# Rotary half-swap by transfers, aggregated statistics and a new order on every engine

**Trace summary.** How to read it: one execution, slowest core, us unless ns; L and a number is a source line. 1 busy time by engine, 2 the same in 40 slices (tenths; PEclk the granted TensorE clock), 3 DMA queues, 4 the chain that set the end, 5 groups by cost and what they waited for, 6 DMA issues and landing times.

```text
span 1013.4 us, 20273 instructions
## 1 busy us (share of the span) xinstructions
PE 894.4 (88%) x7236; PEld 696.7 (69%) x7236; DVE 759.8 (75%) x2303; ACT 509.9 (50%) x1018; POOL 537.1 (53%) x777
## 2 busy tenths in 40 slices
PE   4764756799999999999999999999999898898995
PEld 2433444487777878787878777787878577687885
DVE  3456766788898989898888989898887869374442
ACT  2444433545555656556464655565554545344332
POOL 1123360447383838375664748383737475566444
PEclk9988857699999999999999999999999999999998
DMA  8201000000000000000000000000000000000000
GB/s 238 76 1 37 1 1 1 2 1 2 1 2 12 1 12 1 12 1 12 1 12 1 3 11 2 11 1 12 2 12 1 11 2 11 1 11 1 11 11 21
DMA packets 15572, 14.28 MB, mean 14 GB/s; under 512 B 1392, under 2 KB 13168, under 8 KB 15344
## 3 DMA queue, kind: packets, MB, share of 16 engines
q1 hardware_dynamic: 15472, 12.99, 4.4%
HBM read 8.80 MB, written 4.19 MB: 13 GB/s over the span
## 4 chain that ended last, share of the span: by engine, by line
PE 59%; DVE 13%; POOL 11%; issue 8%; ACT 8%; DMA 1%; POOLq 0%; SPq 0%; ACTq 0%; DVEq 0%
PE bank L912 10%; PE bank L889 4%; POOL wstage L952 3%; PE bank L894 3%; PE bank L896 3%; PE bank L895 3%; PE bank L891 3%; PE bank L890 3%; PE bank L236 3%; PE bank L314 3%; PE bank L318 3%; ACT kphi L497 2%; DVE gu L940 2%; PE bank L384 2%; PE bank L703 2%
## 5 line engine op out<-in xcount | busy, mean ns | idle before, releaser
L952 POOL TENSOR_TENSOR wstage<-gu,cw 128x512 f32<-128x512 f32 x176 | 224.9, 1282 | 228.7 <-DVE gu L940 228.4
L912 PEld LDWEIGHTS bank<-wd_sb,wstage 128*128 128x128 f32 (+1 forms) x1792 | 228.2, 192 | 36.3 <-POOL wstage L952 21.1
L912 PE MATMUL bank<-wd_sb,wstage 128*128 128x128 f32 (+1 forms) x1792 | 239.2, 278 | 7.4 <-POOL wstage L952 7.2
L925 ACT ACTIVATE sil<-bank 128x512 f32<-128x512 f32 (+1 forms) x224 | 132.3, 592 | 194.3 <-PE bank L891 191.6
L940 DVE TENSOR_TENSOR gu<-bank,sil 128x512 f32<-128x512 f32 x176 | 121.2, 689 | 111.2 <-PE bank L896 73.3
L889 PE MATMUL bank<-xh,wg_lo 128*128 128x512 f32 (+1 forms) x224 | 118.5, 529 | 0.0
L894 PE MATMUL bank<-xh,wu_lo 128*128 128x512 f32 (+1 forms) x224 | 89.1, 398 | 8.7 <-ACT sil L925 8.7
L895 PE MATMUL bank<-xl,wu_hi 128*128 128x512 f32 (+1 forms) x224 | 88.8, 397 | 0.0
L896 PE MATMUL bank<-xh,wu_hi 128*128 128x512 f32 (+1 forms) x224 | 88.7, 396 | 0.0
L891 PE MATMUL bank<-xh,wg_hi 128*128 128x512 f32 (+1 forms) x224 | 88.6, 396 | 0.0
L890 PE MATMUL bank<-xl,wg_hi 128*128 128x512 f32 (+1 forms) x224 | 88.6, 395 | 0.0
(11 more groups left out here) (220 smaller groups left out, 1982.0 us busy)
## 6 DMA issues: line engine op xcount, KB each, us to landing
out<-xres SPq DMA_DIRECT2D x16, 256.0 KB, 2.3
cst<-consts SPq DMA_DIRECT2D x1, 1024.0 KB, 7.8
wstage<-wg SPq DMA_DIRECT2D x1, 880.0 KB, 5.1
wstage<-wu SPq DMA_DIRECT2D x1, 880.0 KB, 4.4
wd_sb<-wd SPq DMA_DIRECT2D x1, 832.0 KB, 7.2
xres<-x SPq DMA_DIRECT2D x2, 256.0 KB, 4.4
wqkv_sb<-wqkv SPq DMA_DIRECT2D x1, 320.0 KB, 5.2
cst<-consts SPq DMA_DIRECT2D x1, 102.0 KB, 2.7
```

What stands on the lines that cost most here:

```text
L912: ins = pe.matmul(banks[4][:, i * P:(i + 1) * P], src[:, i * P:(i + 1) * P], wd_sb[0:m, j, :], start=(k == 0 and i == 0), stop=True, skip_ ...
L925: act.activation(sil[0:m, k % 2, :], banks[gate_bank(k)][0:m, :], ACT.Silu).then_inc(x_sil, 1)
L952: pool.tensor_tensor(gc[:, k % 3, :], gu[:, j % 2, :], cw[:, par, :], ALU.mult).then_inc(x_gc, 1)
```

**Timings so far.**

| what | before |
|---|---|
| time, median of 3 runs | 1018.77 us (1015.07 to 1019.63) |
| profiled execution: its time, and its span | 1015.23 us, 1013.4 us |
| PE busy | 894.4 us (88%) |
| DVE busy | 759.8 us (75%) |
| ACT busy | 509.9 us (50%) |
| POOL busy | 537.1 us (53%) |

**Reference program.**

```python
def apply_rope(q, k):                      # on tokens 1..L-1; token 0 is left alone
    t1, t2 = ts[..., 0::2], ts[..., 1::2]
    re = t1 * cos - t2 * sin
    im = t1 * sin + t2 * cos
    rs = stack([re, im], axis=-1).reshape(ts.shape)
...
def _layernorm(x, axis=-1, eps=1e-05):
    m, v = mean(x), var(x)
    return (x - m) / sqrt(v + eps)
...
x = x + _layernorm(attention(_layernorm(x)))       # q, k, v = split(x @ w_qkv.T); rope; features; out @ w_out.T
x = x + _layernorm(mix(_layernorm(x)))             # sigmoid(xr Wr) * (relu(xk Wk)^2 Wv)
x = x + _layernorm(recurrence(_layernorm(x)))      # h = lam h + bu; y = H Wc + u Dp
x = x + _layernorm(experts(_layernorm(x)))         # sum_e w_e (silu(x Wg_e) * (x Wu_e)) Wd_e, and the shared one
```

**Change tried.** The rotary turn needs each channel's partner. Before, the weights held a second copy of the q and k columns with neighbours exchanged, and a second product made the exchanged channels. Now there is one product each for q and k; ScalarE copies it from PSUM to SBUF, and two transfers on SP's queue, one for even and one for odd partitions, write the exchanged copy; VectorE multiplies from SBUF. The five small operations that joined the two halves of the statistics become four aggregations, and mean and variance are used as they come. Most loads of weights are issued by ScalarE instead of SP, behind the first constants. Each engine's order is new: fill and drain are written out operation by operation (the fill now has most of the experts of block 0), and the steady step is ordered anew, with the last four down products of a block in the next step.

```diff
         def aggregate(dve, stats, m, par, seen, done, b):
-            dve.wait_ge(seen, 4 * b + 1)
-            s = stats[:, par, :, :]
-            dve.tensor_tensor(m[:, par, :, 2], s[:, :, 1], s[:, :, 4], ALU.subtract).then_inc(seen, 1)
-            dve.tensor_tensor(m[:, par, :, 3], s[:, :, 2], s[:, :, 5], ALU.add)
-            dve.tensor_tensor(m[:, par, :, 0], s[:, :, 1], s[:, :, 4], ALU.add)
-            dve.wait_ge(seen, 4 * b + 2)
-            dve.scalar_tensor_tensor(out=m[:, par, :, 4], in0=m[:, par, :, 2], scalar=D / 4.0,
-                                     in1=m[:, par, :, 2], op0=ALU.mult, op1=ALU.mult).then_inc(seen, 2)
-            dve.wait_ge(seen, 4 * b + 4)
-            dve.tensor_tensor(m[:, par, :, 1], m[:, par, :, 3], m[:, par, :, 4], ALU.add).then_inc(done, 1)
+            dve.wait_ge(seen, b + 1)
+            for i in range(TPB):
+                ins = dve.bn_aggr(m[:, par, i, :], stats[:, par, i, :])
+            ins.then_inc(done, 1)
...
         def a_products_pe(pe, b, n):
-            m = 2 - 2 * n
-            plain, swapped = a_banks(b)[1 + n]
+            m = 1 - n
+            k = a_banks(b)[1 + n]
             after(pe, A.xt, b + 1)
...
-            pe.matmul(banks[plain][:, :], wqkv_sb[:, m * D:(m + 1) * D], xta[:, :],
+            pe.matmul(banks[k][:, :], wqkv_sb[:, m * D:(m + 1) * D], xta[:, :],
                       start=True, stop=True).then_inc(a_q, 1)
-            emptied[plain] = (a_rot, 4 * b + 2 * n + 1)
-            bank_pe(pe, swapped)
-            pe.matmul(banks[swapped][:, :], wqkv_sb[:, (m + 1) * D:(m + 2) * D], xta[:, :],
-                      start=True, stop=True).then_inc(a_qs, 1)
-            emptied[swapped] = (a_rot, 4 * b + 2 * n + 2)
+            emptied[k] = ((a_raw, 2 * b + n + 1),)
...
         def a_cat_dve(dve, b, n):
...
-            dve.wait_ge(a_q, 2 * b + n + 1)
+            dve.wait_ge(a_raw, 2 * b + n + 1)
             after(dve, a_catr, 2 * b + n)
-            plain, swapped = a_banks(b)[1 + n]
-            dve.tensor_tensor(rot[:, 0, :], banks[plain][:, :], cst[:, C_COS + pos:C_COS + pos + TB],
+            dve.tensor_tensor(rot[:, :], linear(b, n), cst[:, C_COS + pos:C_COS + pos + TB],
                               ALU.mult).then_inc(a_rot, 1)
-            dve.wait_ge(a_qs, 2 * b + n + 1)
-            dve.tensor_tensor(rot[:, 1, :], banks[swapped][:, :], cst[:, C_SIN + pos:C_SIN + pos + TB],
+            dve.wait_ge(a_swap[n], 2 * 16 * (b + 1))
+            dve.tensor_tensor(swapped[:, n, :], swapped[:, n, :], cst[:, C_SIN + pos:C_SIN + pos + TB],
                               ALU.mult).then_inc(a_rot, 1)
...
+        def linear(b, n):
+            return q_lin[:, b % 2, :] if n else k_lin[:, :]
+
+        def a_raw_act(act, b, n):
+            act.wait_ge(a_q, 2 * b + n + 1)
...
+            act.activation(linear(b, n), banks[a_banks(b)[1 + n]][:, :], ACT.Copy).then_inc(a_raw, 1)
+
+        def a_swap_sp(sp, b, n):
+            sp.wait_ge(a_raw, 2 * b + n + 1)
+            after(sp, a_catr, 2 * b + n - 1)
+            sp.dma_start(swapped[0:P:2, n, :], linear(b, n)[1:P:2, :]).then_inc(a_swap[n], 16)
+            sp.dma_start(swapped[1:P:2, n, :], linear(b, n)[0:P:2, :]).then_inc(a_swap[n], 16)
...
-        def together(eng, fill, steady, drain):
+        def together(fill, steady, drain):
-            for i in range(-LF, 0):
-                fill(i)
-            for i in range(0, NB - LQ):
+            fill()
+            for i in range(12):
                 steady(i)
-            for i in range(NB - LQ, NB + 1):
-                drain(i)
+            drain()
...
         def _(act):
+            act.wait_ge(l_consts, 32)
+            act.dma_start(wout_sb[:, :], wout).then_inc(l_attn, 16)
+            load_x(act, 2, NB, l_x[2])
...
+            act.dma_start(wstage[:, :], wg).then_inc(l_gate, 16)
...
             def steady(i):                                       # VectorE
+                if has(i + 5):
+                    stats(dve, nya, i + 5, lambda i: ya[:, i * P:(i + 1) * P], A.ybn, A.ymv, a_yc)
+                if has(i + 7):
+                    a_cat_dve(dve, i + 7, 0)
+                if has(i + 3):
+                    c_y_dve(dve, i + 3)
...
+                if has(i + 7):
+                    a_cat_dve(dve, i + 7, 1)
+                if has(i + 1):
+                    x_chunk_dve(dve, i + 1, 13)
```

More of the change, by code:

```diff
@@ L139, in bank_pe @@
         def bank_pe(pe, k):
-            if k in emptied:
-                after(pe, emptied[k][0], emptied[k][1])
+            for s, n in emptied.get(k, ()):
+                after(pe, s, n)
         def blocks(n):
@@ L216, in normalise @@
             after(dve, ph.tr, b)
+            if ph is C:
+                after(dve, c_ud, b)
             for i in range(TPB):
@@ L463, in a_divide_dve @@
             dve.wait_ge(a_od, NG * (b + 1))
-            after(dve, b_xk, blocks(b - LQ + LB + 1))
+            for s, n in used_dx:
+                after(dve, s, n)
+            used_dx[:] = [(a_on, b + 1)]
             dve.reciprocal(den[:, :], banks[0][:, :]).then_inc(a_den, 1)
@@ L571, in b_mix_dve @@
             after(dve, b_xk, b)
-            after(dve, a_on, blocks(b - LB + LQ))
+            for s, n in used_dx:
+                after(dve, s, n)
+            used_dx[:] = [(b_xk, b + 1)]
             dve.tensor_tensor(dx[:, :], xs[:, par, 1:TB + 1], xs[:, par, 0:TB], ALU.subtract).then_inc(b_dx, 1)
@@ L998, in _, with load_up, store @@
             sp.dma_start(scl_sb[:, :], scl).then_inc(l_attn, 16)
[L999 to L1012, removed]
+            load_x(sp, 1, 2, l_x[1])
+            def load_up():
+                sp.wait_ge(s_wsplit, 2)
+                sp.dma_start(wstage[:, :], wu).then_inc(l_up, 16)
+            def store(b):
                 sp.wait_ge(X.xa, b + 1)
@@ L1015, in _, with fill, steady, drain @@
                              blk(xres, b).rearrange("p (t d) -> p t d", t=TPB)).then_inc(s_out, 16)
+            def fill():
+                a_swap_sp(sp, 0, 0)
+                a_swap_sp(sp, 0, 1)
+                a_swap_sp(sp, 1, 0)
+                a_swap_sp(sp, 1, 1)
+                a_swap_sp(sp, 2, 0)
+                a_swap_sp(sp, 2, 1)
+                a_swap_sp(sp, 3, 0)
+                a_swap_sp(sp, 3, 1)
+                load_up()
+                a_swap_sp(sp, 4, 0)
+                a_swap_sp(sp, 4, 1)
+                a_swap_sp(sp, 5, 0)
+                a_swap_sp(sp, 5, 1)
+            def steady(i):
+                if has(i + 6):
+                    a_swap_sp(sp, i + 6, 0)
+                if has(i - 2):
+                    store(i - 2)
+                if has(i + 6):
+                    a_swap_sp(sp, i + 6, 1)
+            def drain():
+                store(10)
+                store(11)
+                store(12)
+                store(13)
+                store(14)
+                store(15)
+            together(fill, steady, drain)
             sp.wait_ge(s_out, 16 * NB)
@@ L1152, in _ @@
+            together(fill, steady, drain)
         @block.scalar
         def _(act):
+            act.wait_ge(l_consts, 32)
+            act.dma_start(wout_sb[:, :], wout).then_inc(l_attn, 16)
+            load_x(act, 2, NB, l_x[2])
+            for dst, src in ((wr_sb, wr), (wk_sb, wk), (wv_sb, wv), (mu_sb, mu)):
+                act.dma_start(dst[:, :], src).then_inc(l_mix, 16)
+            for dst, src in ((wlb_sb, wlb), (bl_sb, bl), (wc_sb, wc), (dp_sb, dp), (gate_sb, gate)):
+                act.dma_start(dst[:, :], src).then_inc(l_rec, 16)
@@ L1534, in _, with fill @@
-            together(pe, fill, steady, drain)
+            def fill():
+                a_front_pe(pe, 0)
+                a_products_pe(pe, 0, 0)
+                sorf_map()
+                a_values_pe(pe, 0)
+                a_products_pe(pe, 0, 1)
+                a_keys_pe(pe, 0)
+                a_front_pe(pe, 1)
+                a_products_pe(pe, 1, 0)
+                a_state_pe(pe, 0)
+                a_front_pe(pe, 2)
+                a_products_pe(pe, 1, 1)
+                a_values_pe(pe, 1)
+                a_keys_pe(pe, 1)
+                a_state_pe(pe, 1)
+                a_query_pe(pe, 0)
+                a_values_pe(pe, 2)
+                a_turn_pe(pe, 1)
+                a_products_pe(pe, 2, 0)
+                a_outputs_pe(pe, 0)
+                a_products_pe(pe, 2, 1)
+                a_front_pe(pe, 3)
+                a_out_pe(pe, 0)
+                a_keys_pe(pe, 2)
+                a_state_pe(pe, 2)
+                a_query_pe(pe, 1)
+                b_front_pe(pe, 0)
+                a_products_pe(pe, 3, 0)
+                a_outputs_pe(pe, 1)
+                b_key_pe(pe, 0)
+                a_values_pe(pe, 3)
+                a_out_pe(pe, 1)
+                b_in_pe(pe, 0)
+                b_value_pe(pe, 0)
+                a_products_pe(pe, 3, 1)
+                a_keys_pe(pe, 3)
+                a_front_pe(pe, 4)
+                a_query_pe(pe, 2)
```

(182 more changed lines are left out.)

1465 lines of the change are left out of this document (777 added, 688 removed).

**Estimate beforehand.** The prediction took the matrix engine to bound the steady part and latency the fill. Savings of 19 us (products), 28 us (fill) and 10 us (drain) sum to 57 us, giving about 961 us, range 925 to 995.

**Outcome.** Faster: a run takes 8.4% less time than it did.

The kernel after the change took 932.01 us (median of four runs) against 1016.98 us, a ratio of 0.9159 with a 95% interval of 0.9125 to 0.9193. The three runs behind the ratio are 930.88, 931.54 and 932.49 us; a fourth, 1004.99 us, ran at a lower TensorE clock (0.844 over the run) and is left out. The profiled execution took 930.88 us and has a span of 929.0 us.

What follows compares the result with a forecast made beforehand.

Steps and rivals of the forecast that it cites:

- The products: Ten blocks after the fill: removing the swapped q and k products saves 1.7 to 2.0 us per block, 17 to 20 us.
- The fill: Start of the kernel, taken as bound by latency: a denser order saves an estimated 25 to 30 us.
- the statistics' chain: In the fill, small VectorE operations per aggregation: four aggregations should cost no more than four of those, about 1.1 us.
- The drain: Between 800 and 900 us the matrix engine idles 10.8 us; a new drain order should recover about 10 us.
- The steady part: Matrix engine bounds it, busy 97.6 of 100 us; the only matrix wait left is 7.5 us behind the exponentials.
- The feared loss: Swaps' landing time stalls chunk products 4 us per block, 64 us over 16 blocks, giving about 1026 us; slower: chance 0.06.

**Why the prediction was right, and which terms were too small.**

The forecast was 961 us with a range of 925 to 995, and faster; 932 us was measured, 85 us less than before. **The main cause of the gain is the new order together with the lighter statistics: in the new order the matrix engine is fed without a gap, but only when VectorE's statistics no longer wait for GpSimd.** With the old order kept, the new statistics alone took 1009 us (ratio 0.992, 8 us). With the new order (its transfers and loads included), old statistics and doubled products it was 990 us (0.975, 25 us). With order and statistics both new and the products still doubled it was 955 us (0.939): 62 us, where the two alone give 33. The removed products are the other 24 us. The forecast did not see that order and statistics depend on each other. Its range held by its width: the sum of 57 us was 28 us short of the 85.

- **The products, 17 to 20 us for ten blocks: right.** The step was read from the busy time of their records, 2.0 us per block less some overlap, beside a nearly full matrix engine. With each product issued twice in the new kernel, the part behind the fill grew by 17.3 us and the whole time by 23.5 us, as the products of the fill count too.
- **The fill, 25 to 30 us: near, but by other means.** The first product of the experts, which ends the fill, came at 171.4 us, 195.1 us before: 23.7 us. I had laid part of it to the statistics' chain. With the statistics alone renewed in the old order that mark stayed (196.8 us), and with the order new, the old statistics and the products doubled it was 174.5 us. The order shortens the fill. It does so although its start is later: the first matmul comes at 30.2 us, 13.5 us before, since the loads now issue on ScalarE ahead of its first work. With the loads on SP again the kernel took 928.7 us against 932.0, with overlapping intervals, because the exchange of the first keys then waits behind them.
- **The drain, about 10 us: this term was too small by 17 us.** It was read from the idle time of one stretch of 100 us. No rotary product is left from the first expert product of the eleventh block on (745.9 us before, 688.5 us after). From there to the last copy of an output bank it took 257.7 us and takes 230.7: 27 us. The matrix engine's idle time is 18 us of that. The rows give, for the first ten blocks and for the last six, the length and then PE's busy time; before, then after:

```profile
195.06:745.90 550.84, 538.53 (x4516) 424.00 (x4512) 480.39 (x1417) 313.40 (x627) 326.82 (x470) 1.00 0.02 5
745.90:1003.60 257.70, 238.61 (x1525) 196.71 (x1521) 161.89 (x516) 115.14 (x223) 146.28 (x182) 0.99 0.03 7
...
171.40:688.50 517.10, 514.12 (x4471) 414.84 (x4471) 422.27 (x1375) 322.59 (x648) 358.81 (x478) 1.00 0.05 16
688.50:919.20 230.70, 229.76 (x1523) 194.32 (x1522) 147.14 (x492) 116.40 (x225) 151.34 (x186) 1.00 0.03 8
```

- **The steady part, nothing beside the products: this is the step that failed.** I took the one listed wait of 7.5 us (behind ScalarE's exponentials, from 300 to 750 us) for all that was left there, and gave the statistics no price. The first ten blocks shrank by 33.7 us, from 550.8 to 517.1, of which 17.3 us are products; the other 16 us had no term. A single step of one block fell from 55.06 to 51.22 us, 3.84 us, of which the products are 1.73 us. Of the 60.7 us by which the part behind the fill shrank, 43.4 us are not products, where I had only the drain's 10. Recorded idle time of the matrix engine, 31.4 us before and 3.9 us after, is 27.5 us of these. Most of the rest is under the records: the first product of each chunk, whose record seems to cover delays at its start as well, fell from 118.5 to 106.6 us in all (529 to 476 ns each). With the new statistics in the old order it stayed at 118.5 us, so the order brought this.
- **Why order and statistics need each other.** The five small operations of the old statistics take two inputs from SBUF, and such an operation took until GpSimd's running two-input operation ended: 0.87 and 1.23 us on 4 elements per partition, against 0.15 us with GpSimd free. VectorE's chunk products stand behind them. In the new order with the old statistics 110 of 111 small operations that started beside such a GpSimd operation ended with it, the first products of the chunks waited 24.5 us in all for VectorE, and after one such gap, of 1.99 us, products started up to 0.43 us apart instead of 0.23. Aggregations take one input and took 0.157 us on average throughout; issued twice in the new kernel they cost nothing (930.7 us). The Trainium skill, in "SBUF — State Buffer", section "Who interferes with whom", says that a VectorE instruction with two SBUF inputs contends with a GpSimd instruction that reads SBUF, and one with at most one such input, outside the two-port modes, does not. The trace agrees, with 1.23 us against 0.157 us. In the old order this waiting costs little (8 us), since the matrix engine waits for other engines there: with the new statistics it still waited 8.3 us for ScalarE's exponentials and 6.2 us for GpSimd's routed products between 200 and 800 us.
- **The feared loss did not come.** It was a stall of 4 us per block behind the swap transfers. A transfer lands in 2.0 to 2.1 us (median), and VectorE waited for them 9.9 us in the whole run, 0.9 us of it between 200 and 900 us.

What stays open: GpSimd's part was read from coinciding ends, 110 of 111 in one trace; no run took GpSimd's operations away. The doubled aggregations raised VectorE's busy time by 24 us, which is more than the old statistics' added work without their waits (some 13 of 89 us, an estimate), so that occupied time as such is not the cause as far as tried. Of the 34 us that the old statistics cost in the new order, 21.5 show as idle time of the matrix engine between 200 and 800 us (busy 577.9 us against 599.4); the rest was not divided further.

**What to carry to other kernels.**

An order that feeds the matrix engine tightly is worth its full amount only when the operations ahead of each chunk have a steady length. So look first for small VectorE operations with two SBUF inputs that meet GpSimd's, and replace them: that was worth 34 us in the tight order and 8 us in the loose one. A list of waits shows only part of a bottleneck's loss; compare its busy time with the stretch, the length of a step with the work in it, and read a drain over its whole length. When two edits depend on each other, run each alone and both together before dividing the gain between them.

**What the runs showed of the hardware.**

The issue of one small load can hold an engine for long. On ScalarE's queue, behind the load of 14 blocks of x, the issue of a 64 KB load took 13.11 us, and all of ScalarE's work stood behind it. From the chain of waits of the kernel after, first 60 us:

```profile
6.48 0.86 ACTq L998
7.37 13.11 ACTq L1230
20.51 0.46 ACTq L1230
...
30.23 1.10 PE bank L230 x4
```

On SP's queue the same issue took 13.50 us before and 12.40 us with the loads put back there; the next load of 64 KB took 0.46 us on ScalarE's queue and 0.43 us on SP's. That it goes with the place behind the large load is read from these three runs; no run moved it. The Trainium skill, in "DMA: Bandwidth & Descriptors", section "Issuing engines are not separate DMA queues", says that issuing from several engines saves only the sequencer's time, usually small beside the transfer. Here that time was 13.11 us, so the measurement decides.

The hold between VectorE and GpSimd works the other way too. In the new kernel GpSimd's chunk product takes 1.27 us, as at 427.23 us; the one at 423.00 us took 1.93 us, where VectorE ran two two-input operations of the rotation back to back from 422.52 to 423.80 us.

In the new order with the old statistics, a gap of 1.99 us was followed by products that start 0.40 to 0.43 us apart, where 0.23 us is the rule; a product of 512 columns in 0.43 us is the lower clock level of 1.2 GHz. The granted clock, third from the end of a row, was 1.00 from 420 to 430 us, and then:

```profile
430.00:434.00 4.00, 3.81 (x10) 3.00 (x11) 3.93 (x12) 2.13 (x5) 3.70 (x5) 0.57 0.00 0
434.00:444.00 10.00, 10.00 (x73) 7.86 (x72) 4.59 (x19) 4.56 (x11) 6.52 (x8) 1.00 0.09 30
```

The engine worked on without a pause between the two rows. The Trainium skill, in "TensorE: Matmul & The Clock Gate", section "What's actually happening", has it that the default state is throttled and activity releases the throttle; the trace agrees.
